# Post-norm transformer of two layers: v projection moved between score tiles, last head projected from its strips, residuals added in PSUM

## The diff under test

- **v.** `EARLY_V` becomes (5, 0): five v tiles before the first score tile in the first attention, none in the second; the other tiles of v come one after each score tile, from tile 0 on. The first two score tiles wait only for the units whose banks they use. ScalarE takes v out of PSUM in both attentions, and VectorE's v additions are gone: the v bias is added later to y (`split` and `own_head`), to the 128 features or strips of a partition.
- **Last head.** The parts of head 15 are no longer made, nor sent into token order. `project_last` multiplies its quotient as it stands, in float32, with the 16 rows of the output weights that belong to it, four matmuls per token tile: each takes 32 partitions (a strip, 32 tokens) and writes its own 32 partitions of the tile's bank. In the second attention tiles 0 to 3 are finished before tiles 4 to 7 are begun. The six matmuls that keep the clock up are gone. bo comes in through a row of ones in the same product.
- **x.** In the first attention `residual` adds x on TensorE by 32 matmuls of 128 columns with an identity (16 pairs of low and high part), and its load in token order and GpSimd's additions are gone. In the second attention VectorE still adds x. In the last scatter `residual` adds x by one float32 matmul of 256 columns per tile, six ahead of the scatter and two after its fourth tile; each tile has its own half bank. `NormStage` reads the sums from PSUM in the first attention and in the last stage.

```diff
-EARLY_V = (8, 8)
+EARLY_V = (5, 0)
+LEAD = 16
...
-            sp.dma_start(mem["bias_v"][:, :], dram["bias_v"].broadcast_to([P, D])).then_inc(rest_in, 16)
-            sp.dma_start(mem["bias_o"][:, :], dram["bias_o"].broadcast_to([P, D])).then_inc(rest_in, 16)
+            sp.dma_start(mem["bias_v"][:, :], dram["bias_v"]).then_inc(rest_in, 16)
+            sp.dma_start(mem["last_raw"][:, :, :], dram["w_last"]).then_inc(rest_in, 16)
...
-                sp.dma_start(mem["x"][:, :, :], dram["x_tok"]).then_inc(extra_in, 16)
...
-            store_heads(sp, H - 1, range(QUADS // 2), own_step, 10)
-            if not rope:
-                sp.wait_ge(extra_in, 16)
+            sp.wait_ge(own_stored, 16 * QUADS)
...
-            pe.wait_ge(unit_out, 8)
-            for s in range(2 * NT):
+            for s in range(LEAD):
+                if s < 2:
+                    pe.wait_ge(unit_out, s + 7)
                 scores(s, 0)
                 scores(s, 1)
-                if s % 2 and s // 2 + EARLY_V[layer] < NT:
-                    project_v(s // 2 + EARLY_V[layer])
+                if s + EARLY_V[layer] < NT:
+                    project_v(s + EARLY_V[layer])
             pe.wait_ge(v_out, NT)
             for t in range(H * NT):
                 for n in range(2):
                     transposed_scores(t, n)
-                    if t + 2 * NT < H * NT:
-                        scores(t + 2 * NT, n)
+                    if t + LEAD < H * NT:
+                        scores(t + LEAD, n)
                     elif causal:
-                        idle_scores(t + 2 * NT, n)
+                        idle_scores(t + LEAD, n)
...
+            def residual(t):
+                toks = slice(t * P, (t + 1) * P)
+                for k in range(KD):
+                    for part in ("xt_l", "xt_h"):
+                        pe.matmul(out_bank(t)[:, k * P:(k + 1) * P], mem[part][:, k, toks], mem["ident_r"][:, :],
+                                  start=k == 0 and part == "xt_l" and t % 2 == 0, stop=False, skip_group_check=True)
             def project_out(t, k):
-                toks, w = slice(t * P, (t + 1) * P), slice(k * D, (k + 1) * D)
-                return product(pe, out_bank(t), (yt_h[:, k, toks], yt_l[:, k, toks]),
-                               (mem["wa_h"][:, w_o, w], mem["wa_l"][:, w_o, w]), k == 0 and t % 2 == 0, k == KD - 1)
-            pe.wait_ge(group_low, 1)
+                rows, toks, w = slice(0, P - k * HD), slice(t * P, (t + 1) * P), slice(k * D, (k + 1) * D)
+                product(pe, out_bank(t), (yt_h[rows, k, toks], yt_l[rows, k, toks]),
+                        (mem["wa_h"][rows, w_o, w], mem["wa_l"][rows, w_o, w]), rope and k == 0 and t % 2 == 0, False)
+            def project_last(t):
+                n, toks = (H - 1) % 2, slice(t * STRIP, (t + 1) * STRIP)
+                for c in range(QUADS):
+                    rows = slice(c * 2 * HD, (c + 1) * 2 * HD)
+                    mm = pe.matmul(out_bank(t)[rows, :], own[rows, n, toks], mem["last_raw"][rows, layer, :],
+                                   start=False, stop=True, skip_group_check=True)
+                mm.then_inc(o_ready, 1)
             pe.wait_ge(scores_free, H * NT)
-            for t in range(NT):
-                project_out(t, 0)
-            for _ in range(6):
-                keep_warm(0, HALF)
-            pe.wait_ge(group_low, 2)
-            pe.wait_ge(own_stored, 2 * 16 * QUADS)
-            for t in range(NT):
-                project_out(t, 1).then_inc(o_ready, 1)
+            if not rope:
+                pe.wait_ge(ident_ready, 1)
+                for t in range(NT):
+                    residual(t)
+            for g in range(2 if rope else 1):
+                tiles = range(4 * g, 4 * g + 4) if rope else range(NT)
+                if g == 0:
+                    pe.wait_ge(group_low, 1)
+                for t in tiles:
+                    project_out(t, 0)
+                if g == 0:
+                    pe.wait_ge(group_low, 2)
+                    pe.wait_ge(own_stored, 16 * QUADS)
+                for t in tiles:
+                    project_out(t, 1)
+                if g == 0:
+                    pe.wait_ge(own_step, 9 - rope)
+                for t in tiles:
+                    project_last(t)
...
+            def v_to_sbuf(tile):
+                act.wait_ge(v_ready, tile + 1)
+                act.activation(v_ones[:, :, tile, 0:HD], bank(tile % 2, 0, D).rearrange("p (h d) -> p h d", d=HD),
+                               ACT.Copy).then_inc(v_out, 1)
+            for tile in range(EARLY_V[layer]):
+                v_to_sbuf(tile)
+            for s in range(LEAD):
+                if s + EARLY_V[layer] < NT:
+                    v_to_sbuf(s + EARLY_V[layer])
...
+                act.activation(mem["ident_r"][:, :], mem["consts"][:, C_ID:C_ID + P], ACT.Copy).then_inc(ident_ready, 1)
...
-            store_heads(act, H - 1, range(QUADS // 2, QUADS), own_step, 10)
...
-                pool.wait_ge(extra_in, 16)
-                for t in range(NT):
-                    pool.tensor_tensor(mem["x"][:, t, :], mem["x"][:, t, :], mem["bias_o"][:, :], ALU.add).then_inc(biased, 1)
...
+                if h == H - 1:
+                    if not rope:
+                        dve.wait_ge(own_step, count + 3)
+                        dve.tensor_scalar(own[:, n, :], own[:, n, :], mem["bias_v"][:, KD + n:KD + n + 1], None, ALU.add).then_inc(own_step, 1)
+                    return
...
-            if not rope:
-                dve.wait_ge(biased, NT)
             for t in range(NT):
                 dve.wait_ge(o_ready, t // 2 * 2 + 2)
-                dve.tensor_tensor(mem["x"][:, t, :], out_bank(t), mem["x"][:, t, :], ALU.add).then_inc(o_out, 1)
-                dve.wait_ge(o_out, t + 1)
+                if rope:
+                    dve.tensor_tensor(mem["x"][:, t, :], out_bank(t), mem["x"][:, t, :], ALU.add).then_inc(o_out, 1)
+                    dve.wait_ge(o_out, t + 1)
...
-        self.count = norm_statistics(dve, self.stats, self.mv, self.mem["x"][:, t, :], t, self.step, self.count)
+        self.count = norm_statistics(dve, self.stats, self.mv, self.source(t), t, self.step, self.count)
...
+            pe.wait_ge(x_back, 16)
+            pe.wait_ge(p_ready, E1)
+            pe.wait_ge(before_ready, NT * E1)
+            def residual(t):
+                pe.matmul(out_tile(t), consts[:, C_ID:C_ID + P], x[:, t, :], start=t % 2 == 0, stop=False, skip_group_check=True)
+            for t in range(NT - 2):
+                residual(t)
             pe.wait_ge(yl_ready, 1)
             pe.wait_ge(hot_t_out, NQ)
-            back = [0]
             for t in range(NT):
-                if t >= 2:
-                    pe.wait_ge(added, t - 1)
-                terms = [(e, s, y) for e in back for s in range(ST) for y in y_parts]
-                for n, (e, s, y) in enumerate(terms):
-                    mm = pe.matmul(bank(ROW + t % 2, 0, D), one_hot_t[:, e, s, t * P:(t + 1) * P], y[:, e, s, :],
-                                   start=n == 0, stop=n == len(terms) - 1)
+                if t == 4:
+                    residual(NT - 2)
+                    residual(NT - 1)
+                terms = [(s, y) for s in range(ST) for y in y_parts]
+                for n, (s, y) in enumerate(terms):
+                    mm = pe.matmul(out_tile(t), one_hot_t[:, 0, s, t * P:(t + 1) * P], y[:, 0, s, :],
+                                   start=False, stop=n == len(terms) - 1, skip_group_check=True)
                 mm.then_inc(back_ready, 1)
...
-            dve.wait_ge(x_back, 16)
             for t in range(NT):
-                dve.wait_ge(back_ready, t + 1)
-                dve.tensor_tensor(x[:, t, :], bank(ROW + t % 2, 0, D), x[:, t, :], ALU.add).then_inc(added, 1)
-                dve.wait_ge(added, t + 1)
+                dve.wait_ge(back_ready, t // 2 * 2 + 2)
```

67 lines of the change are left out of this document (31 added, 36 removed).

## The computation

```python
# stage 1: causal attention, 16 heads of 16, with biases
q = einsum(x, Wq) + bq;  k = einsum(x, Wk) + bk;  v = einsum(x, Wv) + bv
y = softmax(q k^T / 4 + causal mask) v;  out = y @ Wo + bo
# stage 2: mixture of 8 experts (top 2) and a shared expert
# stage 3: full attention, 16 heads of 16, rotary q and k, no biases
out = softmax(rope(q) rope(k)^T / 4) v @ wo.T
# stage 4: mixture of 4 experts, each takes its best 256 tokens
out[sel_idx] += (gelu(tok @ W1[i]) @ W2[i]) * p
```

## Baseline

| what | value |
|---|---|
| median of 3 runs (lowest to highest) | 675.67 us (674.67 to 679.52) |
| the profiled execution, its span | 676.05 us, 674.3 us |
| busy: TensorE, VectorE, ScalarE, GpSimd | 581.6, 516.3, 359.5, 183.7 us |
| first attention, from its first unit to its last transpose | 11.8 to 189.4 us |
| second attention, the same | 316.2 to 559.1 us |
| end of the last down product to the last square root | 657.8 to 669.7 us |

### Profiler output for the unedited kernel

The page is one execution under the profiler, slowest core; times in us unless marked ns, Lnnn a source line. Parts: engine busy times, 40 slices in busy tenths (PEclk is TensorE's granted clock), DMA queues, the critical chain, the costliest instruction groups (busy, mean ns, idle before and its releaser), DMA issues. The chain is left out here.

```text
span 674.3 us, 12699 instructions
## 1 busy us (share of the span) xinstructions
PE 581.6 (86%) x4689; PEld 398.2 (59%) x4689; DVE 516.3 (77%) x1029; ACT 359.5 (53%) x700; POOL 183.7 (27%) x296
## 2 busy tenths in 40 slices
PE   3989999998389999984989999999999956998894
PEld 2745555555357888873864444444444443888893
DVE  5797888885647766676759899999998468899726
ACT  3226677774245444442221788888888726155542
POOL 4334545554012222231320001111111001246620
PEclk9959999999769999995985899999999987698997
DMA  4534564542231111001260243534432134314431
GB/s 167 69 89 69 78 90 82 85 85 49 55 117 48 47 47 47 24 1 50 32 76 1 33 58 56 69 48 65 61 54 53 40 133 129 121 47 159 125 79 62
DMA packets 27542, 47.16 MB, mean 70 GB/s; under 512 B 13232, under 2 KB 18464, under 8 KB 26208
## 3 DMA queue, kind: packets, MB, share of 16 engines
q1 hardware_dynamic: 22112, 39.11, 28.3%
q0 software_dynamic: 4288, 7.20, 3.9%
q10 hardware_dynamic: 1088, 0.13, 0.1%
HBM read 25.22 MB, written 7.83 MB: 49 GB/s over the span
## 5 line engine op out<-in xcount | busy, mean ns | idle before, releaser
L467 ACT ACTIVATE probs<-ps 128x512 f32<-128x512 f32 x448 | 213.3, 562 | 79.8 <-PE ps L384 79.3
L360 PE MATMUL ps<-k_stack,q_stack 62*128 62x512 f32 x448 | 175.1, 468 | 7.4 <-DVE row_max L560 3.3
L384 PE MATMUL ps<-q_stack,k_stack 64*128 64x512 f32 x448 | 160.5, 436 | 10.2 <-ACT probs L467 6.4
L563 DVE TENSOR_REDUCE row_max<-ps 128x1 f32<-128x1024 f32 x128 | 149.9, 1215 | 16.8 <-PE ps L360 16.8
L384 PEld LDWEIGHTS ps<-q_stack,k_stack 64*128 64x128 f32 x448 | 76.2, 190 | 82.1 <-ACT probs L467 65.9
L399 PE MATMUL ps<-probs,v_ones 128*32 128x256 f32 (+7 forms) x2048 | 116.1, 343 | 2.6 <-ACT probs L467 1.4
L360 PEld LDWEIGHTS ps<-k_stack,q_stack 62*128 62x128 f32 x448 | 80.4, 200 | 37.8 <-DVE row_max L563 16.9
L560 DVE CUSTOM_DVE_ANT_0 y_sums<-ps,wide_mask 128x1024 f32<-128x1024 f32 (+7 forms) x128 | 91.4, 755 | 13.5 <-PE ps L360 12.3
L399 PEld LDWEIGHTS ps<-probs,v_ones 128*32 128x32 f32 x2048 | 51.4, 110 | 45.5 <-ACT probs L467 15.0
L899 POOL TENSOR_TENSOR w_chunk_l_m<-y_sums,w_chunk_h_m 128x512 fp32r<-128x512 f32 (+1 forms) x24 | 24.2, 1032 | 102.6 <-ACT w_chunk_h_m L957 95.3
L518 POOL TENSOR_SCALAR_AFFINE_SELECT probs<-probs 128x128 f32<-128x128 f32 x128 | 39.1, 313 | 45.7 <-ACT probs L467 44.4
(11 more groups left out here) (209 smaller groups left out, 1121.5 us busy)
## 6 DMA issues: line engine op xcount, KB each, us to landing
y_sums<-in_w_experts SPq DMA_DIRECT2D x8, 1024.0 KB, 4.7
y_sums<-in_w_chunks SPq DMA_DIRECT2D x12, 384.0 KB, 3.1
q_stack<-part_rows SPq DMA_DIRECT2D x32, 128.0 KB, 3.4
k_stack<-part_rows SPq DMA_DIRECT2D x32, 128.0 KB, 3.9
head_sums<-sums POOLq DMA_DIRECT2D x28, 128.0 KB, 2.0
q_stack<-part_rows SPq DMA_DIRECT2D x32, 64.0 KB, 4.0
k_stack<-part_rows SPq DMA_DIRECT2D x32, 64.0 KB, 4.0
q_stack<-max_rows SPq DMA_DIRECT2D x128, 2.0 KB
```

Of the source, the lines that this page charges most:

```text
L360: mm = pe.matmul(scores_bank(s, a, b), stack("q_stack", h, slice(0, TOP))[:, qt * P:(qt + 1) * P], stack("k_stack", h, slice(0, TOP))[:, a ...
L384: pe.matmul(bank(at % 3, 0, b - a), stack("k_stack", h, slice(0, SIDE))[:, kt * P:(kt + 1) * P], stack("q_stack", h, slice(0, SIDE))[:, a: ...
L467: act.activation(probs[:, t % 4, a:b], bank(at % 3, 0, b - a), ACT.Exp).then_inc(exp_done, 1)
L563: dve.tensor_reduce(row_max[:, h % 2, qt:qt + 1], scores_bank(s, 0, end), AX.X, ALU.max).then_inc(scores_free, 1)
```

## Forecast, written ahead of the run

TensorE works 86% of the span, so the prediction sought places where it idles or waits on one engine. Gains 6.0 + 1.6 + 6.4 + 3.3 + 2.0 = 19.3 us gave 656.4 for the median, range 648 to 666.

## Measured

Run time went down by 2.6%.

The changed kernel took 661.27 us in the median of four executions (655.23 to 666.94) against 676.97 for the kernel before, a ratio of 0.9737 with an interval of 0.9683 to 0.979: faster. The profiled execution took 655.23 us (span 653.5).

A forecast was written before the change was run, and what follows sets the result against it.

The forecast's parts named there:

- v in the second attention: Second attention's start: 48 v matmuls leave the path, first maximum at about 341.75 instead of 347.99; gain 6.0 us.
- 1.19 at full clock against VectorE's 1.27. The cover just suffices: Second attention's start: a v tile plus a score tile cost TensorE 1.19 us, within VectorE's 1.27 per maximum.
- if score tiles in the first ten microseconds come slower than 1.3 each: Second attention's start: a sign that the prediction is wrong, score tiles slower than 1.3 us each.
- v in the first attention: First attention's start: five v tiles stay ahead, first maximum at 30.0 instead of 31.77; gain 1.6 us.
- Tiles 5 to 7 then fit under the long maxima: First attention's start: remaining v tiles fit under maxima of tiles 0 to 2, losing 0.1 or 0.2 us.
- the last of the prediction's signs: Attention starts: prediction is wrong if time gained at a start comes back before the exponentials run evenly.
- End of the first attention: First attention's end: last square root at 178.8 instead of 185.42; gain 6.6, taken as 6.4 us.
- x = 0.51: Last head in project_last: TensorE's pace per token tile, four f32 matmuls on four quarters, taken as 0.51 us.
- End of the second: Second attention's end: last square root at 551.9 instead of 555.19; gain 3.3 us.
- Last scatter: Last scatter: six residual matmuls in TensorE's idle 2.17 us, last square root at 667.9 instead of 669.67; gain 2.0 us.
- The quarters: Last head, both attentions: rival that four quarters in one bank take turns, 678 or 695 us; chance 0.13.
- Cold v: Second attention's start: rival that the clock falls while v lies between score tiles, 661 or 665 us; chance 0.07.

The follow-up runs named there:

- e11: The changed kernel again, unaltered; median 660.67 us, ratio 0.9753 to the kernel before, profiled execution 659.39 us.
- e1: The changed kernel with all eight v tiles of both attentions ahead of the first score tile again; 667.16 us, ratio 0.9832 to the kernel before.
- e3: The changed kernel with two score tiles, then two v tiles, in both attentions; 662.18 us, ratio 0.9787 to the kernel before.
- e9: The changed kernel with x added by VectorE in the first attention again, without the 32 residual matmuls; 662.56 us against 660.67 for the changed kernel.
- e10: The changed kernel with the second attention's last head stored and projected as before; median 4.1 us above e11's.
- e8: The changed kernel with x added by VectorE in the last scatter, no residual matmuls there; median 4.6 us higher, ratio 0.9865.
- e4: The kernel before with EARLY_V = (8, 0), so v follows every second score tile in the second attention; 681.57 us, ratio 1.0059 to the kernel before.
- e7: The changed kernel with the last head's 32 quarter matmuls ordered by quarter, all token tiles of one, then the next; 682.35 us in one execution.
- e2: The changed kernel with one v tile per two score tiles in the second attention, v spread later in the first; 668.47 us, ratio 0.9854 to the kernel before.
- e5: As e2, but with v tiles 0 and 1 behind score tiles 0 and 1 in the second attention; 662.18 us, ratio 0.9765 to the kernel before.
- e6: e3 plus three unread score matmuls behind each head 1 score tile in the second attention; 662.66 us, ratio 0.9797 to the kernel before.
- e12: e6 with ScalarE's table load moved earlier by one exponential of a constant; 657.43 us, ratio 0.9708 to the kernel before.

## Review

### Why the prediction was right, and where not

The forecast was 656.4 us, the range 648 to 666, faster with 0.84. The median is 661.27, inside the range, and the result faster. The sum of gains was 19.3; the medians differ by 15.7, and the traces of before and e11 by 17.1 at the last square root. So the traces explain 2.2 of the 4.9 us by which the median is off; the rest is not accounted for, beside four executions that lie 11.7 apart. That the profiled execution came within 1.2 us of the forecast is luck, the 4 us of the last stage. By the steps:

*v in the second attention, 6.0 forecast.* The mechanism was right: the first maximum follows the last unit 6.3 us sooner. The size was off: 4.9 to 5.1 arrived at head 1 (e1 undoes it at 4.45). The term that failed is "1.19 at full clock against VectorE's 1.27. The cover just suffices". I added up rates that each came from a stretch of one form of matmul. Interleaved, the two tiles take 1.56, so VectorE waits 0.34 five times and head 0 takes 1.5 us longer than before. e3 shows that the difference goes with the number of changes between the forms. By the prediction's own sign, "if score tiles in the first ten microseconds come slower than 1.3 each", it was wrong here, though the range held.

*v in the first attention, 1.6.* Only 0.3 to 0.4 arrived (37.80 for 38.11, 45.05 for 45.31, with the last unit 0.13 later). "Tiles 5 to 7 then fit under the long maxima" failed for the same reason: 1.5 us per pair of tiles against causal maxima of 1.22, 1.09 and 0.96, with waits of 0.27, 0.34 and 0.43. That is the last of the prediction's signs, time gained at a start that comes back: 1.55 at the first maximum, 0.3 at the last. With pairs (e3) the maxima of head 0 are ready 10.67 behind the last unit in place of 11.68.

*End of the first attention, 6.4.* 6.6 at the last square root and 6.1 at the router's input, so right in sum. x = 0.51 was 0.46, the first statistics 173.80 for 173.5, 0.53 a tile for 0.55, the last square root 178.69 for 178.8. What I hadn't asked is what each half of the edit is worth: e9 gives all of it to the strips. The residuals cost 3.6 (3.1 forecast) plus slower reads of PSUM.

*End of the second, 3.3.* 3.1: the wait before pair 4 and 5 was 0.82 (0.9 forecast). e10 confirms it.

*Last scatter, 2.0.* 2.5 at the last square root, with residual matmuls of 0.40 where I took 0.5; 2.0 at the end of normalization, where the reads of PSUM take 1.90 in place of 1.38. That the clock stays up through the scatter (e8) wasn't in the forecast.

*Not in the sum.* The eight rope units cost 0.6 more: 2.80 us each where they had 2.72, because a 512-column matmul takes 0.233 instead of 0.227 at the same granted clock, in every kernel built from the changed one, and 0.227 in e4. The code of the units is the same; that their operands lie at other addresses, since the change alters the buffers, was not tested, so the cause is open. The last stage's 4 us in the profiled execution are a matter of when the clock falls.

*The rivals.* The quarters don't take turns; the rule of the Trainium skill that I weighed (TensorEngine Tiling (Array Packing), Gotcha 1: PSUM Pressure) doesn't hold in the form that would have mattered here. Four 32x32 tiles on four row tiles, each with its own quadrant of one PSUM bank, ran together at 0.48 us for four, where one alone, in e7, needs 0.44. The narrower case of the Trainium skill's page PSUM — Partial Sum Buffer (PSUM bank collisions raise a hardware error), two row tiles in the same quadrant of a bank, occurs in no run here, so nothing here contradicts it. "Cold v" didn't happen, but the reason I gave against it was weak: that the clock had stayed up through 1.6 us of idle time before. In e2 it fell right behind a gap of 1.45 us, and in e3 it stayed up behind the same gap. The changed kernel has both things that kept it up in other runs, v tile 0 in that gap (as e5) and one v tile for each score tile behind it (as dense as e3), and the prediction names neither, so its 0.07 was too sure.

### What to carry to other kernels

A pace added up from two kinds of matmul holds only if they run in long stretches. Where tiles of 62 and 128 rows alternate, price each change too (0.38 us there and back here), or group them by two. When work is taken off the path by spreading it between other work, look first at what it leaves TensorE to do in each wait: an order with fewer conflicts on paper (e2) lost to denser ones, because it ran at half clock for over 30 us, while the same order without the gap (e5) and a denser one with it (e3) held the clock for over 10. Fillers that compute nothing brought the exponentials 1.1 us forward in the trace (e6), and with the table load out of the way 3.1 (e12). An edit that moves a step from one engine to another can come out at nothing inside a package that gains 6 us (e9); only the part alone shows it.

### What I had not expected of the hardware

The granted clock fell in e7 while TensorE was counted as busy without a break, in a stretch of matmuls on one 32x32 quarter at a time. One such matmul took 0.44 us at full clock and four beside each other, into one bank, 0.48. f32 matmuls of 128x128x256 with an identity took 0.40 each, 0.11 the fp32r ones of 128 columns. In the last scatter the clock fell in the three traces in which TensorE idled 2.2 to 2.4 us before it and in none of the eleven in which residual matmuls filled that time. And behind the same idle gap of 2.7 us in stage 4 the clock fell in twelve of fourteen traces and didn't in two, which is worth 4 us: one profiled execution can be that far off the kernel's usual time without a single row that looks wrong.
